# Four small sums and maxima of a two-layer graph kernel recast as fp32r products on eight cores

## The chip, the cores and the metric

The kernel runs on all 8 cores of one Trainium2 chip, in two dies of four cores. Each core works on two of the 16 graphs, and no core waits for another. The metric is the device time of the slowest core in microseconds (us), as the median of several runs.

## What is computed

The reference takes 16 graphs of 512 nodes with 256 features. Both layers begin with a layer norm and a relu, and both add their result to x.

```
h = relu(layernorm(x))
q, k, v = h Wq' + bq, h Wk' + bk, h Wv' + bv
w = adj * exp(q k');  w = w / rowsum(w);  x = x + w v
h = relu(layernorm(x))
q, k = split(h Wqk);  v = h Wv1
w_i = mask_i / 16 * dot(q_i, sum_j adj_ij * mask_j * k_j)
x = x + softmax(w over the 512 nodes)[:, None] * v
```

The second layer's softmax runs over all nodes of a graph. It needs one maximum and one sum per graph, over 128 partitions and four columns.

## The kernel before

One core holds a graph as four row tiles (T = 4) of 128 nodes, one node per partition. The 256 features are two halves of 128 (KD = 2). `first` and `second` are the two graphs of a core. The five engines each have one program, written out by hand in the order in which it runs, and they meet only through semaphores. TensorE (PE) runs the products, ScalarE (ACT) the exponentials and the high parts, VectorE (DVE) the low parts, statistics and scores, GpSimd (POOL) powers, masks and the first graph's last addition, SyncE (SP) nearly all DMAs.

Precision is kept by splitting a float32 operand into a high part, stored as F32R (fp32r, float32 with a shorter mantissa), and a low part, the rest, also in F32R. A full product is then three F32R products: high by high, high by low, low by high. A few small products are plain float32. Nearly all products are issued by the helper `accumulate`, whose matmul is line 674.

The biases of queries and keys enter the scores as a column of the values product and one scalar, the dot product of the two biases. VectorE makes that per partition (`bqbk_col`, lines 568 to 571), TensorE sums it over partitions with a float32 product against `ones` (line 872), VectorE copies it into `bias_cols` (line 584), and `v_low` adds it to `e_row` (line 458).

The second layer's scores of a graph end in `row_score` (line 488), which leaves one column of `w_log` per tile. The first graph's maximum and sum over partitions are made on VectorE (`over_partitions`) in the shadow of other work. The second graph's go over TensorE, between the last products `values2`, in these steps:

1. `log_weights_transposed` (line 838): TensorE transposes w_log, 128 x 4, to 4 x 128. It stands inside `values2_beside(first, 2)`, after three of its six products.
2. `tile_maxima` (lines 495 and 497): VectorE takes the maximum of each of the four rows and spreads it, negated, over 128 columns.
3. `maxima_to_all` (line 842): TensorE transposes that back, so every partition has the four values.
4. `maximum` (line 534): VectorE takes the least of the four.
5. `exp_w` (line 310): ScalarE takes the exponential and, in the same instruction, its sum over the columns (`w_sum`).
6. `sum_to_all` (line 846): TensorE sums w_sum over partitions, one float32 product with `ones` as stationary operand.
7. `inverse_sum` (line 538) on VectorE and `softmax` (line 315) on ScalarE give `soft`, the weights.
8. VectorE multiplies each value tile with its weight and adds it to x1 (line 664, four times), and SP stores.

TensorE's last rows are `values2(first, 1)`, `values2_beside(first, 2)`, `values2(first, 3)`, step 3, `values2(second, 0)`, step 6, `values2(second, 1)`, `(second, 2)` and `(second, 3)`. Each value tile is six products of 256 columns.

## Time and profile before

| | us |
|---|---|
| median of 3 runs | 78.07 |
| lowest and highest | 77.98, 78.45 |
| profiled execution, whole | 78.31 |
| its span, slowest core (core 4) | 76.5 |
| span of the other cores | 75.5 to 76.0 |
| TensorE busy in the span | 72.1 (94%) |
| VectorE busy | 57.0 (74%) |
| ScalarE busy | 32.3 (42%) |
| GpSimd busy | 23.8 (31%) |

The span runs from the first to the last instruction of the slowest core; the rest of the execution, 1.8 us, lies around it. Busy times of matmuls (PE) and weight loads (PEld) overlap, and the end of a matmul is modelled, so the distance from one start to the next tells more than the length of one. Lines such as L846 are lines of the kernel before.

### The profile page before, as it was taken

The page shows a single profiled execution, that of the slowest core. Times are in us where ns is not written, and L with a number is a line of the kernel's source. Part 1 is how long each engine was busy: PE and PEld are TensorE (multiplying, and loading weights), DVE is VectorE, ACT ScalarE, POOL GpSimd, SP SyncE. Part 2 cuts the span into 40 slices and gives each one's busy share as a digit, 9 for nine tenths or more (in the row PEclk, how much of TensorE's full clock was granted, in tenths as well). Part 3 has the DMA queues.
Part 4 walks back from the last instruction along what each step waited for, and adds up shares of the span by engine and source line. Part 5 has one row for each costly group of instructions (what it writes and reads, how often), then busy time and mean ns, then how long its engine had stood idle before and what let it go on. Part 6 is the DMA issues. An engine that isn't in the chain of part 4 may idle for free.

```text
span 76.5 us, 1223 instructions; the slowest of 8 cores (75.5 to 76.5 us)
## 1 busy us (share of the span) xinstructions
PE 72.1 (94%) x432; PEld 63.7 (83%) x432; DVE 57.0 (74%) x171; ACT 32.3 (42%) x62; POOL 23.8 (31%) x27
## 2 busy tenths in 40 slices
PE   4999999999899999999999999999999999999950
PEld 4997888996588899999978889998888788899940
DVE  0039869679899936999886999498988978984460
ACT  0600284658999709002569885000055051405400
POOL 4003400050299200000589999400600000126400
PEclk9999999999999999999999999999999999999999
DMA  0693089897899999900000000000000000000563
GB/s 0 194 218 140 4 242 278 285 358 142 74 152 341 293 366 412 402 21 9 0 0 0 4 0 0 0 0 0 0 0 9 0 0 0 0 4 0 206 224 118
DMA packets 3174, 8.60 MB, mean 112 GB/s; under 512 B 352, under 2 KB 992, under 8 KB 2784
## 3 DMA queue, kind: packets, MB, share of 16 engines
q1 hardware_dynamic: 2880, 8.00, 35.6%
q10 hardware_dynamic: 288, 0.52, 2.5%
q8 instruction: 3, 0.05, 0.2%
q14 instruction: 3, 0.02, 0.1%
HBM read 7.48 MB, written 1.05 MB: 111 GB/s over the span
## 4 chain that ended last, share of the span: by engine, by line
PE 69%; issue 10%; DMA 6%; DVE 4%; ACT 4%; POOL 2%; POOLq 0%
PE ps L674 65%; DMA x_in<-x 6%; PE ps L681 4%; ACT xn L268 3%; DVE st L395 2%; POOL rstd L216 1%; ACT vh L289 1%; POOL rstd L220 1%; DVE x L664 1%; DVE ve L408 0%; DVE mom L400 0%; DVE mom L405 0%; DVE nmr L422 0%; PE ps L846 0%; PE ps L842 0%
## 5 line engine op out<-in xcount | busy, mean ns | idle before, releaser
L216 POOL TENSOR_TENSOR rstd<-ve,neg_half 128x4 f32<-128x4 f32 x3 | 3.5, 1179 | 24.1 <-DVE ve L408 24.1
L232 POOL TENSOR_TENSOR adj_in<-adj_in,mask_all 128x512 f32<-128x512 f32 x8 | 10.1, 1297 | 1.0 <-DVE xn L428 1.0
L674 PE MATMUL ps<-vl,Ph 128*128 128x256 f32 x32 | 7.9, 281 | 0.0
L674 PE MATMUL ps<-vh,Ph 128*128 128x258 f32 x32 | 7.9, 282 | 0.0
L851 PE MATMUL ps<-ones 128*128 128x128 f32 x30 | 6.2, 391 | 1.1 <-POOL ones L239 1.0
L237 POOL TENSOR_TENSOR x<-sv,x 128x256 f32<-128x256 f32 x4 | 3.0, 744 | 13.6 <-ACT sv L320 13.5
L851 PEld LDWEIGHTS ps<-ones 128*128 128x128 f32 x30 | 5.8, 298 | 1.3 <-POOL ones L239 1.0
L395 DVE BATCH_NORM_STATS2 st<-x_in 128x6 f32<-128x256 f32 x8 | 2.9, 416 | 4.8 <-DMA x_in<-x 4.8
L674 PE MATMUL ps<-hTh,sTh 128*128 128x512 f32 x16 | 6.5, 405 | 0.0
L466 DVE TENSOR_TENSOR ps<-ps,adjT_in 128x512 f32<-128x512 f32 x8 | 5.4, 694 | 1.3 <-ACT ps L294 1.3
L674 PE MATMUL ps<-hTl,sTh 128*128 128x512 f32 x16 | 6.3, 396 | 0.0
L674 PEld LDWEIGHTS ps<-vh,Ph 128*128 128x128 f32 x32 | 6.1, 190 | 0.0
L674 PE MATMUL ps<-hTh,sTl 128*128 128x512 f32 x16 | 6.1, 401 | 0.0
L674 PEld LDWEIGHTS ps<-vl,Ph 128*128 128x128 f32 x32 | 6.0, 188 | 0.0
L488 DVE CUSTOM_DVE_ANT_0 w_products<-ps,adj_in,mask_scaled 128x512 f32<-128x512 f32 x8 | 5.7, 746 | 0.3 <-PE ps L674 0.2
L274 ACT ACTIVATE xn<-x,nmr,rstd 128x256 f32<-128x256 f32 x4 | 2.2, 594 | 8.7 <-DVE nmr L422 8.7
L223 POOL TENSOR_TENSOR x_in<-x_in,bv_all 128x1024 f32<-128x1024 f32 x2 | 4.8, 2412 | 3.2 <-DMA bv_all<-bv 3.2
L268 ACT ACTIVATE xn<-x_in,nmr,rstd 128x256 f32<-128x256 f32 x5 | 2.9, 595 | 6.6 <-DVE nmr L562 5.8
L294 ACT ACTIVATE ps<-ps,e_row 128x512 f32<-128x512 f32 x8 | 5.2, 661 | 1.1 <-PE ps L674 0.9
L470 DVE TENSOR_TENSOR Pl<-ps,Ph 128x512 fp32r<-128x512 f32 x8 | 5.4, 685 | 0.2
L298 ACT ACTIVATE Ph<-ps 128x512 fp32r<-128x512 f32 x8 | 4.8, 599 | 0.9 <-DVE ps L466 0.9
L289 ACT ACTIVATE vh<-ps 128x512 fp32r<-128x512 f32 x4 | 2.4, 591 | 6.2 <-PE ps L674 6.2
(149 smaller groups left out, 201.6 us busy)
## 6 DMA issues: line engine op xcount, KB each, us to landing
adj_in<-adj SPq DMA_DIRECT2D x2, 1024.0 KB, 17.9
adjT_in<-adjT SPq DMA_DIRECT2D x2, 512.0 KB, 9.7
adjT_in<-adjT SPq DMA_DIRECT2D x1, 1024.0 KB, 18.1
x_in<-x SPq DMA_DIRECT2D x1, 512.0 KB, 6.4
wqkT_sb<-wqkT SPq DMA_DIRECT2D x1, 512.0 KB, 7.4
mask_all<-nodemask SPq DMA_DIRECT2D x2, 256.0 KB, 15.6
out<-x SPq DMA_DIRECT2D x2, 256.0 KB, 2.4
out<-x SPq DMA_DIRECT2D x4, 128.0 KB, 2.0
```

What stands on the lines that cost most here:

```text
L216: nc.gpsimd.tensor_tensor(rstd[:], ve[:], neg_half[:], ALU.pow).then_inc(rstd_sem, 1)
L223: nc.gpsimd.tensor_tensor(x_in[n.number][:], x_in[n.number][:], bv_all[:].rearrange("p (o d) -> p o d", o=1).to_broadcast([P, T, D]), ALU. ...
L232: nc.gpsimd.tensor_tensor(adj_t, adj_t, mask_all[n.number][:], ALU.mult).then_inc(adjm_ready, 1)
L268: nc.scalar.activation(xn[:, t], x_in[n.number][:, t], ACT.Identity, bias=nmr1[:, t:t + 1], scale=rstd1[:, t:t + 1]).then_inc(xn_by_act, 1)
L294: nc.scalar.activation(score_bank(t), score_bank(t), ACT.Exp, bias=e_row[:, t:t + 1]).then_inc(exp_ready, 1)
L298: nc.scalar.activation(Ph[:, t], score_bank(t), ACT.Identity).then_inc(ph_ready, 1)
L395: nc.vector.bn_stats(st1[:, t], x_in[n.number][:, t]).then_inc(stats1, 1)
L466: nc.vector.tensor_tensor(score_bank(t), score_bank(t), adjT_in[n.number][:, t], ALU.mult).then_inc(p_ready, 1)
L470: nc.vector.tensor_tensor(Pl[:, t], score_bank(t), f32(Ph[:, t]), ALU.subtract).then_inc(pl_ready, 1)
L488: nc.vector.tensor_tensor_reduce(out=w_products[:, t], in0=ps[:, BANK_S2[n.number][t]], in1=adj_in[n.number][:, t], scale=mask_scaled[:, n ...
L674: mm = nc.tensor.matmul(out_ap, stationary, moving, start=begins and i == 0, stop=ends and i == len(pairs) - 1)
L851: nc.tensor.matmul(ps[:, BANK_WARM, 0:P], ones[:], ones[:], start=True, stop=True)
```

## The change

The bias scalar: `bqbk_col` is split into a high and a low column (`bqbk_parts`, F32R) by two new VectorE steps, the product with `ones` is one F32R product with two columns, and `e_row` adds both columns.

The second graph's maximum: VectorE reduces w_log to one column `w_max` in F32R. TensorE turns it into a row with an F32R product against `ident_r`, an F32R copy of the identity that GpSimd makes at the start. VectorE takes the maximum of the row, `w_top` (a row of two elements, the second zero). A product of one row of `ones` with w_top gives it to all partitions, and VectorE negates it. The product of w_max stands behind the whole of `values2(first, 2)`.

The second graph's sum: VectorE splits w_sum into a high and a low column (`w_sum_parts`), TensorE sums both over partitions in one F32R product, VectorE adds the two results, takes the reciprocal and multiplies w_exp by it. ScalarE's `softmax(second)` is gone.

TensorE's rows from the second half of `values2(first, 2)` on, before (`w_log` are the log weights):

```order
L674 MATMUL ps<-W1h,h2Tl 128x256
L838 MATMUL ps<-ident,w_log 4x128
L674 MATMUL ps<-W1h,h2Th 128x256
L674 MATMUL ps<-W1l,h2Th 128x256
L674 MATMUL ps<-W1h,h2Tl 128x256
L674 MATMUL ps<-W1h,h2Th 128x256
```

And after:

```order
L701 MATMUL ps<-W1h,h2Th 128x256
L701 MATMUL ps<-W1l,h2Th 128x256
L701 MATMUL ps<-W1h,h2Tl 128x256
L856 MATMUL ps<-ident_r,w_max 1x128
L701 MATMUL ps<-W1h,h2Th 128x256
```

The small product has moved three products later, to the border between two value tiles, and has one output row instead of four. The products at lines 842 and 846 keep their places between value tiles.

VectorE's last rows before, with what each waits for (`x_1` is the second graph's x1):

```order
L495 TENSOR_REDUCE max<-ps 4x1 [waits wlogT_psum]
L497 TENSOR_SCALAR neg_max<-ps,max 4x128 [waits max4_ready]
L534 TENSOR_REDUCE neg_max<-ps 128x1 [waits max_psum]
L538 RECIPROCAL w_inv<-ps 128x1 [waits sum_psum]
L664 SCALAR_TENSOR_TENSOR x_1<-ps,soft,x_1 128x256 [waits v2_psum1,soft_ready]
```

And after:

```order
L502 TENSOR_REDUCE w_max<-w_log 128x1 [waits w_ready]
L507 TENSOR_REDUCE w_top<-ps 1x1 [waits wmaxT_psum,row_consts]
L543 TENSOR_SCALAR neg_max<-ps 128x1 [waits max_psum]
L547 CAST w_sum_parts<-w_sum 128x1 [waits wexp_ready]
L549 TENSOR_TENSOR w_sum_parts<-w_sum,w_sum_parts 128x1 [waits sum_parts]
L554 TENSOR_REDUCE w_total<-ps 128x1 [waits sum_psum]
L556 RECIPROCAL w_inv<-w_total 128x1 [waits total_ready]
L558 TENSOR_SCALAR soft<-w_exp,w_inv 128x4 [waits winv_ready]
L691 SCALAR_TENSOR_TENSOR x_1<-ps,soft,x_1 128x256 [waits v2_psum1,soft_ready]
```

Where four small steps stood ahead of the last four, eight stand now. Two of them come between ScalarE's exponential and the sum product.

The diff, without the declarations of tiles and semaphores:

```diff
-        bias_cols = sb("bias_cols", [P, KD + 1])
-        sbias, bqbk = bias_cols[:, 0:KD], bias_cols[:, KD:KD + 1]
+        bias_cols = sb("bias_cols", [P, KD + 2])
+        sbias, bqbk_high, bqbk_low = bias_cols[:, 0:KD], bias_cols[:, KD:KD + 1], bias_cols[:, KD + 1:KD + 2]
...
                                     pattern=[[-1, P]], channel_multiplier=1).then_inc(const_ready, 1)
+            nc.gpsimd.memset(w_top[:].bitcast(F32), 0.0).then_inc(row_consts, 1)
+            pool.wait_ge(const_ready, 3)
+            nc.gpsimd.tensor_copy(ident_r[:], ident[:]).then_inc(row_consts, 1)
             for half, part in enumerate(HALVES):
...
             softmax_v(first, T - 1)
-            softmax(second)
         @block.vector
...
                                         ).then_inc(vl_ready, 1)
-                nc.vector.tensor_scalar(e_row[:, tiles], ps[:, banks, D], bqbk, None, ALU.add).then_inc(e_ready, 1)
+                nc.vector.tensor_scalar(e_row[:, tiles], ps[:, banks, D], bqbk_high, bqbk_low, ALU.add, ALU.add
+                                        ).then_inc(e_ready, 1)
             def weigh(n, t):
...
                                                ).then_inc(w_ready, 1)
-            def tile_maxima(n):
-                dve.wait_ge(wlogT_psum, 1)
-                nc.vector.tensor_reduce(max4[:], small(n, 0, P)[0:T], AX_X, ALU.max).then_inc(max4_ready, 1)
-                dve.wait_ge(max4_ready, 2)
-                nc.vector.tensor_scalar(neg_max4[:], small(n, 0, P)[0:T], max4[:], -1.0, ALU.max, ALU.mult
-                                        ).then_inc(negmax4_ready, 1)
+            def partition_maxima(n):
+                dve.wait_ge(w_ready, n.count(T, T))
+                nc.vector.tensor_reduce(w_max[:], w_log[n.number][:], AX_X, ALU.max).then_inc(wmax_ready, 1)
+
+            def top(n):
+                dve.wait_ge(row_consts, 2)
+                dve.wait_ge(wmaxT_psum, 1)
+                nc.vector.tensor_reduce(w_top[:, 0:1], small(n, 0, P)[0:1], AX_X, ALU.max).then_inc(wtop_ready, 1)
             def over_partitions(tile_value, number, op, finish, done):
...
                                 winv_ready)
-            def maximum(n):
+            def negated_maximum(n):
                 dve.wait_ge(max_psum, 1)
-                nc.vector.tensor_reduce(neg_max[:], small(n, MAX_COL, T), AX_X, ALU.min).then_inc(negmax_ready, 1)
-
-            def inverse_sum(n):
+                nc.vector.tensor_scalar(neg_max[:], small(n, MAX_COL, 1), -1.0, None, ALU.mult).then_inc(negmax_ready, 1)
+
+            def partition_sums(n):
+                dve.wait_ge(wexp_ready, n.count(1, 1))
+                nc.vector.tensor_copy(w_sum_parts[:, 0:1], w_sum[:]).then_inc(sum_parts, 1)
+                dve.wait_ge(sum_parts, 1)
+                nc.vector.tensor_tensor(w_sum_parts[:, 1:2], w_sum[:], f32(w_sum_parts[:, 0:1]), ALU.subtract
+                                        ).then_inc(sum_parts, 1)
+
+            def inverse_sum_softmax(n):
                 dve.wait_ge(sum_psum, 1)
-                nc.vector.reciprocal(w_inv[:], small(n, SUM_COL, 1)).then_inc(winv_ready, 1)
+                nc.vector.tensor_reduce(w_total[:], small(n, SUM_COL, 2), AX_X, ALU.add).then_inc(total_ready, 1)
+                dve.wait_ge(total_ready, 1)
+                nc.vector.reciprocal(w_inv[:], w_total[:]).then_inc(winv_ready, 1)
+                dve.wait_ge(winv_ready, P // 32 + n.number)
+                nc.vector.tensor_scalar(soft[n.number][:], w_exp[:], w_inv[:], None, ALU.mult).then_inc(soft_ready, 1)
             nc.vector.memset(Wvl[:, :, D:VC].bitcast(F32), 0.0)
...
                                            in1=bqbk_1[:], op0=ALU.mult, op1=ALU.add).then_inc(bqbk_ready, 1)
+            dve.wait_ge(bqbk_ready, 2)
+            nc.vector.tensor_copy(bqbk_parts[:, 0:1], bqbk_col[:]).then_inc(bqbk_ready, 1)
+            dve.wait_ge(bqbk_ready, 3)
+            nc.vector.tensor_tensor(bqbk_parts[:, 1:2], bqbk_col[:], f32(bqbk_parts[:, 0:1]), ALU.subtract
+                                    ).then_inc(bqbk_ready, 1)
             for k in range(KD):
...
             dve.wait_ge(bias_psum, 1)
-            nc.vector.tensor_copy(bias_cols[:], ps[:, BANK_BIAS, 0:KD + 1]).then_inc(bias_ready, 1)
+            nc.vector.tensor_copy(bias_cols[:], ps[:, BANK_BIAS, 0:KD + 2]).then_inc(bias_ready, 1)
             dve.wait_ge(wvh_ready, 1)
...
                 row_score(second, t)
-            tile_maxima(second)
-            maximum(second)
-            inverse_sum(second)
+            partition_maxima(second)
+            top(second)
+            negated_maximum(second)
+            partition_sums(second)
+            inverse_sum_softmax(second)
             dve.wait_ge(soft_ready, second.count(1, 1))
...
                                                                  (hl[:, q, rows_t], W1h[:, q]))]).then_inc(v2_psum[n.number], 1)
-            def values2_beside(n, t, between):
-                rows_t = slice(t * P, (t + 1) * P)
-                hh, hl = h2T[n.number]
-                for q in range(KD):
-                    mm = accumulate(v2_tile(n, t), [(hh[:, q, rows_t], W1h[:, q]), (hh[:, q, rows_t], W1l[:, q]),
-                                                    (hl[:, q, rows_t], W1h[:, q])], begins=q == 0, ends=q == KD - 1)
-                    if q == 0:
-                        between()
-                mm.then_inc(v2_psum[n.number], 1)
-
-            def log_weights_transposed(n):
-                pe.wait_ge(w_ready, n.count(T, T))
-                nc.tensor.transpose(small(n, 0, P)[0:T], w_log[n.number][:], ident[:]).then_inc(wlogT_psum, 1)
-
-            def maxima_to_all(n):
-                pe.wait_ge(negmax4_ready, 1)
-                nc.tensor.transpose(small(n, MAX_COL, T), neg_max4[:], ident[0:T, 0:T]).then_inc(max_psum, 1)
+            def partition_maxima_in_row(n):
+                pe.wait_ge(row_consts, 2)
+                pe.wait_ge(wmax_ready, 1)
+                nc.tensor.matmul(small(n, 0, P)[0:1], w_max[:], ident_r[:], start=True, stop=True).then_inc(wmaxT_psum, 1)
+
+            def maximum_to_all(n):
+                pe.wait_ge(wtop_ready, 1)
+                nc.tensor.matmul(small(n, MAX_COL, 2), ones[0:1].bitcast(F32R), w_top[:], start=True, stop=True).then_inc(max_psum, 1)
             def sum_to_all(n):
-                pe.wait_ge(wexp_ready, n.count(1, 1))
-                nc.tensor.matmul(small(n, SUM_COL, 1), ones[:], w_sum[:], start=True, stop=True).then_inc(sum_psum, 1)
+                pe.wait_ge(sum_parts, 2)
+                nc.tensor.matmul(small(n, SUM_COL, 2), ones[:].bitcast(F32R), w_sum_parts[:], start=True, stop=True
+                                 ).then_inc(sum_psum, 1)
             def warm_up(times):
...
             score_bias(1)
-            pe.wait_ge(bqbk_ready, 2)
-            nc.tensor.matmul(ps[:, BANK_BIAS, KD:KD + 1], ones[:], bqbk_col[:], start=True, stop=True
+            pe.wait_ge(bqbk_ready, 4)
+            nc.tensor.matmul(ps[:, BANK_BIAS, KD:KD + 2], ones[:].bitcast(F32R), bqbk_parts[:], start=True, stop=True
                              ).then_inc(bias_psum, 1)
...
             values2(first, 1)
-            values2_beside(first, 2, lambda: log_weights_transposed(second))
+            values2(first, 2)
+            partition_maxima_in_row(second)
             values2(first, 3)
-            maxima_to_all(second)
+            maximum_to_all(second)
             values2(second, 0)
```

## Rows read from the trace of the kernel before

**Rows 1.** The page: its head, and its chain that ended last.

```profile
span 76.5 us, 1223 instructions; the slowest of 8 cores (75.5 to 76.5 us)
...
PE 69%; issue 10%; DMA 6%; DVE 4%; ACT 4%; POOL 2%; POOLq 0%
```

**Rows 2.** Busy time by stretch: from:to, length, then each engine's busy us, clock.

```profile
20.60:73.70 53.10, 53.06 (x328) 47.11 (x328) 43.15 (x120) 22.72 (x46) 20.21 (x16) 1.00 0.25 82
```

**Rows 3.** Timeline, first 15 us: start, length (us), engine, line, operation [idle before].

```profile
0.99 5.29 PEld L851 LDWEIGHTS ps<-ones 128*128 128x128 f32 x26 [0.99 <-POOL ones L239]
...
6.64 0.71 POOL L220 TENSOR_TENSOR rstd<-ve,neg_half 128x2 f32<-128x2 f32 x1 [4.98 <-DVE ve L408]
...
9.53 0.22 DVE L570 SCALAR_TENSOR_TENSOR bqbk_col<-wq_sb,bqbk 128x1 f32<-128x1 f32 x1
...
10.04 0.75 DVE L574 TENSOR_TENSOR M0l<-ps,M0h 128x256 fp32r<-128x256 f32 x2 [0.29 <-ACT M0h L331]
...
10.84 0.36 PE L872 MATMUL ps<-bqbk_col,ones 128*128 128x1 f32 x2
...
11.31 0.47 PE L674 MATMUL ps<-hTh,M0h 128*128 128x512 f32 x1
...
12.40 0.15 DVE L579 CAST Wvh<-ps 128x2 fp32r<-128x2 f32 x1
...
12.59 0.16 DVE L581 TENSOR_TENSOR Wvl<-ps,Wvh 128x2 fp32r<-128x2 f32 x1
...
14.08 1.41 DVE L395 BATCH_NORM_STATS2 st<-x_in 128x6 f32<-128x256 f32 x4 [0.66 <-DMA x_in<-x]
```

**Rows 4.** Timeline of TensorE's products, 68.8 to 71.6 us.

```profile
68.79 0.27 PE L674 MATMUL ps<-W1h,h2Tl 128*128 128x256 f32 x1
68.91 0.27 PE L838 MATMUL ps<-ident,w_log 128*4 128x128 f32 x1
...
69.14 0.28 PE L674 MATMUL ps<-W1l,h2Th 128*128 128x256 f32 x1
...
69.96 0.28 PE L674 MATMUL ps<-W1h,h2Tl 128*128 128x256 f32 x1
70.17 0.22 PE L842 MATMUL ps<-ident,neg_max 4*128 4x4 f32 x1
...
70.55 0.28 PE L674 MATMUL ps<-W1l,hTh 128*128 128x256 f32 x1
...
71.02 0.28 PE L674 MATMUL ps<-W1h,hTl 128*128 128x256 f32 x1
71.13 0.32 PE L846 MATMUL ps<-w_sum,ones 128*128 128x1 f32 x2
...
71.51 0.28 PE L674 MATMUL ps<-W1l,hTh 128*128 128x256 f32 x1
```

**Rows 5.** Timeline of VectorE and ScalarE, 69.2 to 74.2 us.

```profile
69.21 0.28 DVE L495 TENSOR_REDUCE max<-ps 4x1 f32<-4x128 f32 x1 [0.41 <-PE ps L838]
...
69.53 0.34 DVE L497 TENSOR_SCALAR neg_max<-ps,max 4x128 f32<-4x128 f32 x1
...
70.43 0.16 DVE L534 TENSOR_REDUCE neg_max<-ps 128x1 f32<-128x4 f32 x1 [0.56 <-PE ps L842]
...
70.63 0.30 ACT L310 ACTIVATE w_exp<-w_log,neg_max 128x4 f32<-128x4 f32 x1 [0.52 <-DVE neg_max L534]
...
70.83 0.19 ACT L310 ACTIVATION_READ_ACCUMULATOR w_exp<-w_log,neg_max 128x1 f32 x1
...
71.49 0.17 DVE L538 RECIPROCAL w_inv<-ps 128x1 f32<-128x1 f32 x1 [0.90 <-PE ps L846]
...
71.69 0.30 ACT L315 ACTIVATE soft<-w_exp,w_inv 128x4 f32<-128x4 f32 x1 [0.31 <-DVE w_inv L538]
...
72.02 1.48 DVE L664 SCALAR_TENSOR_TENSOR x<-ps,soft,x 128x256 f32<-128x256 f32 x3 [0.37 <-ACT soft L315]
...
73.72 0.48 DVE L664 SCALAR_TENSOR_TENSOR x<-ps,soft,x 128x256 f32<-128x256 f32 x1 [0.22 <-PE ps L674]
```

More of the change, by code:

```diff
@@ L89, in graph_layers_kernel @@
         bqbk_1, bqbk_col = sb("bqbk_1", [P, 1]), sb("bqbk_col", [P, 1])
+        bqbk_parts, ident_r = sb("bqbk_parts", [P, 2], F32R), sb("ident_r", [P, P], F32R)
+        w_sum_parts, w_total = sb("w_sum_parts", [P, 2], F32R), sb("w_total", [P, 1])
+        w_top, w_max = sb("w_top", [1, 2], F32R), sb("w_max", [P, 1], F32R)
         wvT_sb, wqkT_sb, wv1_sb = sb("wvT_sb", [P, KD, D]), sb("wqkT_sb", [P, 2 * KD, D]), sb("wv1_sb", [P, KD, D])
@@ L124, in graph_layers_kernel @@
         w_log = [sb(f"w_log{i}", [P, T]) for i in range(B)]
-        max4, neg_max4, neg_max = sb("max4", [T, 1]), sb("neg_max4", [T, P]), sb("neg_max", [P, 1])
+        neg_max = sb("neg_max", [P, 1])
         fold, spread = sb("fold", [P, 6]), sb("spread", [P, 32])
@@ L136, in graph_layers_kernel @@
         wv_landed, wv1_landed, bv_landed = sem("wv_landed"), sem("wv1_landed"), sem("bv_landed")
+        row_consts, sum_parts, total_ready = sem("row_consts"), sem("sum_parts"), sem("total_ready")
         ones_ready, const_ready, v_ones = sem("ones_ready"), sem("const_ready"), sem("v_ones")
@@ L163, in graph_layers_kernel @@
         adjm_ready, s2_psum, w_ready = sem("adjm_ready"), sem("s2_psum"), sem("w_ready")
-        wlogT_psum, fold_done = sem("wlogT_psum"), sem("fold_done")
-        max4_ready, negmax4_ready = sem("max4_ready"), sem("negmax4_ready")
+        wmaxT_psum, fold_done = sem("wmaxT_psum"), sem("fold_done")
+        max4_ready, wmax_ready, wtop_ready = sem("max4_ready"), sem("wmax_ready"), sem("wtop_ready")
         max_psum, negmax_ready, wexp_ready = sem("max_psum"), sem("negmax_ready"), sem("wexp_ready")
```

## The prediction

> **What bounds the kernel now.** I read the page's first part and its chain first. The chain that ended last is mostly TensorE (PE 69%), and almost all of that is the shared matmul line L674 [rows 1]. The table by stretches then shows where: from 20.60 to 73.70 us TensorE is busy 53.06 of 53.10 us at a granted clock of 1.00, which is the upper level, 2.4 GHz [rows 2]. So in that stretch whatever is added to TensorE's own queue, or makes its queue stand still, is added to the end, and work of the other engines costs nothing until TensorE waits for it. Ahead of it the order is set elsewhere: VectorE's statistics of the second graph start at 14.08 us after 0.66 us idle, released by the transfer of x_in [rows 3]. What TensorE does before 14 us is not on that path. Last I read the tail, row by row for TensorE [rows 4], then for VectorE and ScalarE [rows 5], because the second softmax sits there between the last products.
>
> In the tail TensorE starts a product of 256 columns every 0.117 us (69.14 to 69.96 is seven steps, 0.82 us) [rows 4]. Counting starts against that step gives what each small product costs: the transpose L838 stands in 68.79 to 69.14, three steps with it, so it costs one, 0.12 us. L842 stands in 69.96 to 70.55, 0.59 us where two steps are due: 0.36 us. L846 stands in 71.02 to 71.51, 0.49 us for two steps: 0.26 us, and it is recorded as two passes [rows 4]. After the last product VectorE has one row left, L664 at 73.72, 0.22 us idle ahead of it and released by TensorE [rows 5]: VectorE has only 0.22 us of slack in the tail.
>
> **The change part by part.**
>
> *Bias scalar (L872, now F32R, in parts).* VectorE gets two one-column steps behind L570. L570 starts at 9.53 and takes 0.22, so the first starts near 9.77; the nearest pair of the same kind, L579 and L581, starts 0.19 us apart, so the second starts near 9.96 and the M0l step that stands at 10.04 moves by 0.1 us at the most [rows 3]. TensorE doesn't ask for M0l before 11.3, so that is hidden. On TensorE the product goes from two passes to one; it ends now at 11.20 and the next product starts at 11.31 [rows 3]. At most some 0.1 us is won there, and it is lost again at the wait for x_in at 14.08, which is the cover. Without that cover it would count as -0.1. The e_row step takes two column scalars instead of one, four times, at the same shape: 0. Total 0.
>
> *GpSimd's memset and copy of ident.* GpSimd idles 4.98 us ahead of L220 [rows 3], and neither stands before the constants that SP's and ScalarE's queues wait for. A copy of 128 columns would have to take nearly 5 us to delay anything. 0. No DMA is moved past any wait.
>
> *Row of maxima (L838 to the new product).* VectorE first reduces w_log over four columns. L838 started at 68.91, so w_log was ready by then; the reduction, 0.16 us as L534 [rows 5], is done at 69.07 and TensorE, which now comes to the product behind a whole value tile, is there at 68.79 plus four steps, 69.26. No wait, slack about 0.15. The product has one stationary column and 128 moving ones, as L838 had four and 128: 0.12 us, that is 0 net. Bounds: nothing less than 0 (a product of 256 columns takes the same step); above, the warm-up's fp32 passes of 128 columns, 26 loads in 5.29 us, 0.20 each [rows 3], which would be +0.09. I take 0, as L838 is nearer in place and shape. VectorE's maximum of the row follows 0.30 us behind the product's start, as L495 behind L838: 69.56, 0.28 long, 69.84. Before, neg_max4 was done at 69.53 + 0.34 = 69.87 [rows 5]. Moving the product later is thus paid by leaving out L497.
>
> *Maximum to all (L842 to a product with one row).* Still a stationary of few partitions and all 128 columns, between full products. I take L842's 0.36, net 0; below, -0.24, if what was slow was the transpose of four rows and one step of 0.12 is enough. Then L534's place is taken by a one-column step, 70.43 as before; ScalarE's exponential at 70.63 and its sum at 70.83, done 71.02 [rows 5].
>
> *Sum over partitions in two parts.* This is the term that counts. Before, TensorE loaded L846 as soon as ScalarE was done: the product stands at 71.13, one step behind 71.02, so no wait showed. Now VectorE stands between: copy at 71.05, the subtraction 0.19 later at 71.24 as L579 to L581 [rows 3], done at 71.40, 0.05 to TensorE, 0.05 for the load, product at 71.50: 0.37 us later than 71.13. Queued behind it are all products of value tiles 1 to 3 of the second graph, which the end waits for. One pass falls away, half of L846's 0.26: -0.13. Net +0.24 us. Bounds of the pair: one step alone (0.16 instead of 0.35), net +0.05; 0.32 a step, as L495 to L497 [rows 5], and 0.28 for the last, net +0.49. I take 0.19 a step, since L579 and L581 are this very operation pair.
>
> A page bears on this. The Trainium skill, VectorE: DVE Perf Modes, "The TRN2 errata — SBUF-src ops pay a fixed extra latency per instruction", gives 58 cycles plus the elements at 0.96 GHz for such a step, an estimate of 0.06 us; the pair would take 0.12 and the sum would be near +0.0. The 0.19 between L579 and L581 speaks against it [rows 3]. The Trainium skill, FP8 and Floating Point Precision, "TensorE Precision Notes", counts four passes for true FP32; three quarters of L846 would then fall away, 0.20, and the sum would be +0.17. The trace records two passes.
>
> *Weights on VectorE.* Product 71.50; the reduction of the two sums about 0.25 behind, as L534 behind L842: 71.75; the reciprocal 0.19 on, 71.94; soft 72.13; the first L664 at 72.32 instead of 72.02. ScalarE's L315 with 0.30 us goes. Four L664 follow at 0.50 (1.48 us for three, the last 0.48) [rows 5]: the fourth could start at 73.82. TensorE's end has moved to 73.72 + 0.24 = 73.96, so TensorE still releases it, with 0.14 us left. The last stores move along.
>
> **Sum.** 0 + 0 + 0 + 0 + 0.24 = +0.24 us. The profiled execution took 78.31 us in all, with a span of 76.5 on its slowest core; that makes 78.55. It is 0.24 above the median of 78.07, so for the median I say 78.3. About 1% (0.8 us) is what a measurement of this kernel can tell from no change, so this is a forecast of no change with a small loss inside it.
>
> **The rivals.**
> 1. *The pair of steps is nearly free*: the second overlaps the first and the sum product waits only 0.16: +0.05, median 78.1. For it: small steps that don't depend on each other follow closely on this engine. Against: here the second waits for the first by semaphore, as L581 does. The page's 58 cycles would land here as well, by its own figure.
> 2. *The one-row product doesn't stall TensorE*: it takes one step, the product starts at 70.08, VectorE at 70.34, ScalarE is done at 70.93, the sum product stands at 71.41, and the next but one at 71.66 instead of 71.51: +0.15, median 78.2. For it: L838 with four columns had no stall. Against: L842's few rows are what the new product shares.
> 3. *Slower: VectorE becomes the end.* If each dependent small step takes 0.32 us, as L495 to L497, the subtraction starts at 71.37, the sum product at 71.76, reduction 72.01, reciprocal 72.33, soft 72.65, L664 at 72.97 and the fourth at 74.47: +0.75. With the row product at the warm-up's 0.20 it is +0.84, median 78.9. It decides once the first L664 starts less than 1.50 us ahead of TensorE's end (later than 72.46 by my sum); from there VectorE sets the end. Against: one-column steps are recorded at 0.15 to 0.17.
> 4. *The change doesn't do what it says*: the F32R products still run as two passes. Then -0.13 is not had: +0.37, median 78.4.
>
> **How the numbers follow.** Forecast (+0.1 to +0.35) 50%; rival 1, 17%; rival 2, 15%; rival 4, 8%; rival 3, 5%; the remaining 5% is a shift ahead of 20 us that I don't see, of either sign. All but rival 3 and part of the rest are within 1%: same 0.93; slower 0.05; faster 0.02, since no term reaches -0.8 us. The three times before lie between 77.98 and 78.45, so the range takes 77.9 at the low end (rival 1 less the spread) and 78.8 at the high end (rival 4 plus the spread, short of rival 3).
>
> **What would show it.** Right: between the last product of the tile before the sum product and the next, a gap of about 0.4 us on TensorE, which starts at the exponential's end and is ended by VectorE's subtraction; one record instead of two for the sum and bias products; the row product near 69.3 with no wait; the last L664 still released by TensorE. The forecast is wrong if TensorE shows no wait ahead of the sum product, if the last L664 follows directly on the one before it with no idle time, if the one-row product stands 0.12 behind its predecessor, or if the statistics at 14.08 have moved.

## The result and the profile after

The changed kernel takes 78.31 us against 78.07, the medians of 21 runs each; the ratio is 1.0033, 95% interval 1.0019 to 1.0048. By the ratio that is 0.26 us (0.15 to 0.37) more. The forecast was 78.3. In some executions a core or a die takes longer; every ratio here goes by the others, and the table below by medians over the eight cores, since core 0 took 78.0 us in the profiled execution of sum_part_alone and 78.3 in that of full_rows_sum_before, late already ahead of the tail.

The profiled execution of the changed kernel has its slowest span on core 1, that of before on core 4. The head and the chain that ended last, from its page:

```profile
span 76.5 us, 1228 instructions; the slowest of 8 cores (76.0 to 76.5 us)
...
PE 84%; DMA 8%; DVE 1%; issue 1%; POOL 1%; ACT 1%; ACTq 0%; POOLq 0%
```

The span is the same 76.5 us as before, although the change costs time. The slowest core of each execution is the one that was late already by then: TensorE begins the second graph's transposes at 20.57 us on core 4 before, at 20.18 on core 1 after, and between 19.55 and 20.57 over the eight cores of the execution before. A loss of 0.3 us can't be read from one span. What can be read is a stretch that has no transfer at its start. I take it from the first product of value tile 2 of the first graph (`values2(first, 2)`). From there to the start of the last product it is 4.84 to 4.86 us on the eight cores before and 5.15 to 5.17 after. Between the second graph's transposes and its start both kernels need 47.9 to 48.0.

The first 15 us of the changed kernel (timeline; the lines answer to [rows 3]):

```profile
1.70 0.29 POOL L251 CAST ident_r<-ident 128x128 fp32r<-128x128 f32 x1
...
8.67 0.15 DVE L593 CAST bqbk_parts<-bqbk_col 128x1 fp32r<-128x1 f32 x1
8.86 0.16 DVE L595 TENSOR_TENSOR bqbk_parts<-bqbk_col,bqbk_parts 128x1 fp32r<-128x1 f32 x1
...
9.90 1.03 PE L719 MATMUL ps<-ident,xn 128*128 128x128 f32 x8
...
11.13 0.25 PE L891 MATMUL ps<-bqbk_parts,ones 128*128 128x2 f32 x1
...
11.60 0.47 PE L701 MATMUL ps<-hTh,M0h 128*128 128x512 f32 x1 [0.22 <-ACT hTh L286]
...
13.62 1.07 DVE L401 BATCH_NORM_STATS2 st<-x_in 128x6 f32<-128x256 f32 x3
```

The two rows of the kernel before that they are compared with, beside those in [rows 3]:

```profile
9.61 1.03 PE L692 MATMUL ps<-ident,xn 128*128 128x128 f32 x8
...
10.57 1.09 ACT L279 ACTIVATE hTh<-ps 128x512 fp32r<-128x512 f32 x2 [0.29 <-PE ps L692]
```

GpSimd's copy of ident takes 0.29 us at 1.70. VectorE's two new steps start 0.19 us apart, as L579 and L581 did. The bias product is one record at 11.13, the next product stands at 11.60, which is 1.70 us behind the first transpose at 9.90. Before, it was 9.61 to 11.31, 1.70 as well. What releases it is now in plain sight, ScalarE's high part of h (hTh). In the kernel before, the first of the two hTh steps ends at 11.17, 0.14 us ahead of the product at 11.31, so the same step fits there. And the statistics at 13.62 have no idle time ahead of them here: x_in was there already. In the execution before, core 4 alone shows a wait for it. From the first graph's first transpose to the second's it is 10.96 us on that core, and 10.26 to 10.47 on the seven others before and all eight after, so the wait is a matter of that core and execution and not of the change.

The tail of the changed kernel (timeline; the lines answer to [rows 4, 5]):

```profile
68.68 0.28 PE L701 MATMUL ps<-W1h,h2Tl 128*128 128x256 f32 x1
...
68.80 0.22 PE L856 MATMUL ps<-ident_r,w_max 128*1 128x128 f32 x1
...
69.03 0.28 PE L701 MATMUL ps<-W1l,h2Th 128*128 128x256 f32 x1
...
69.13 0.28 DVE L507 TENSOR_REDUCE w_top<-ps 1x1 fp32r<-1x128 f32 x1 [0.59 <-PE ps L856]
...
69.50 0.28 PE L701 MATMUL ps<-W1h,h2Tl 128*128 128x256 f32 x1
...
69.71 0.27 PE L860 MATMUL ps<-w_top,ones 1*128 1x2 f32 x1
...
70.01 0.16 DVE L543 TENSOR_SCALAR neg_max<-ps 128x1 f32<-128x1 f32 x1 [0.60 <-PE ps L860]
70.13 0.28 PE L701 MATMUL ps<-W1l,hTh 128*128 128x256 f32 x1
...
70.41 0.19 ACT L317 ACTIVATION_READ_ACCUMULATOR w_exp<-w_log,neg_max 128x1 f32 x1
...
70.60 0.28 PE L701 MATMUL ps<-W1h,hTl 128*128 128x256 f32 x1
70.63 0.15 DVE L547 CAST w_sum_parts<-w_sum 128x1 fp32r<-128x1 f32 x1 [0.46 <-ACT w_exp L317]
70.82 0.16 DVE L549 TENSOR_TENSOR w_sum_parts<-w_sum,w_sum_parts 128x1 fp32r<-128x1 f32 x1
...
71.03 0.27 PE L864 MATMUL ps<-w_sum_parts,ones 128*128 128x2 f32 x1 [0.15 <-DVE w_sum_parts L549]
71.04 0.73 POOL L241 TENSOR_TENSOR x<-sv,x 128x256 f32<-128x256 f32 x1 [0.69 <-ACT sv L327]
...
71.34 0.16 DVE L554 TENSOR_REDUCE w_total<-ps 128x1 f32<-128x2 f32 x1 [0.36 <-PE ps L864]
71.36 0.28 PE L701 MATMUL ps<-W1l,hTh 128*128 128x256 f32 x1
...
71.53 0.16 DVE L556 RECIPROCAL w_inv<-w_total 128x1 f32<-128x1 f32 x1
...
71.73 0.23 DVE L558 TENSOR_SCALAR soft<-w_exp,w_inv 128x4 f32<-128x4 f32 x1
...
72.00 1.35 DVE L691 SCALAR_TENSOR_TENSOR x<-ps,soft,x 128x256 f32<-128x256 f32 x3
...
73.57 0.48 DVE L691 SCALAR_TENSOR_TENSOR x<-ps,soft,x 128x256 f32<-128x256 f32 x1 [0.22 <-PE ps L701]
```

Counted against steps of 0.117 us as in the prediction, the row product L856 costs 0.12 (68.68 to 69.03, three steps with it). The one-row product L860 costs 0.40 (69.50 to 70.13, 0.63 for two steps), 0.04 more than L842. The sum product L864 costs 0.53 (70.60 to 71.36, 0.76 for two), 0.27 more than L846. Between the product at 70.60 and L864 stand ScalarE's end at 70.60, VectorE's copy at 70.63 and its subtraction at 70.82, done at 70.98. The last L691 has 0.22 us of idle time ahead of it and is released by TensorE, exactly as before.

### The profile page after: what moved, and what is told of

The parts are those of the page before. It is cut to its first block, busy times and chain, and to the rows that moved or that the text cites. A ratio compares the mean times of both kernels' runs of the same rounds, so it can differ in the third digit from the quotient of the medians.

```text
span 76.5 us, 1228 instructions; the slowest of 8 cores (76.0 to 76.5 us)
## 1 busy us (share of the span) xinstructions
PE 70.9 (93%) x430; PEld 63.0 (82%) x430; DVE 58.0 (76%) x177; ACT 32.0 (42%) x61; POOL 24.0 (31%) x29
## 4 chain that ended last, share of the span: by engine, by line
PE 84%; DMA 8%; DVE 1%; issue 1%; POOL 1%; ACT 1%; ACTq 0%; POOLq 0%
PE ps L701 79%; DMA wq_sb<-wq_cols 8%; PE ps L708 3%; PE ps L719 1%; ACT hTh L286 1%; DVE x L691 1%; ACTq L47 0%; POOL ident L247 0%; PE ps L864 0%; PE ps L860 0%; POOL ones L243 0%; DVE w_sum_parts L549 0%; DVE neg_max L543 0%; DVE w_sum_parts L547 0%; POOL ident L244 0%
## 5 line engine op out<-in xcount | busy, mean ns | idle before, releaser
L870 PE MATMUL ps<-ones 128*128 128x128 f32 x30 | 5.3, 360 | 1.0 <-POOL ones L243 1.0
L870 PEld LDWEIGHTS ps<-ones 128*128 128x128 f32 x30 | 5.2, 272 | 1.0 <-POOL ones L243 1.0
```

The costliest lines, as they stand in the source:

```text
L870: nc.tensor.matmul(ps[:, BANK_WARM, 0:P], ones[:], ones[:], start=True, stop=True)
```

## The experiments

Theory A: the loss is TensorE's wait for VectorE's two steps. Rival B: it is the maximum's products, above all the one with a single row. Rival C: it lies ahead of 20 us, in the bias part. All kernels are the changed one or the one before, with an edit of which the main lines are shown. Each ratio is to the kernel before, timed beside it.

This table puts them together. The three middle columns are medians over the eight cores of the profiled execution, worked out from the starts in their timelines. They begin at the first product of value tile 2 and go to the start of the last product, to the end of VectorE's last step, and to the end of the span. Over the cores the first two spread by at most 0.03 us, the third by 0.1 to 0.6. The last stores lie between VectorE's end and the span's end.

| kernel | last product | VectorE's end | span's end | ratio to before (95%) |
|---|---|---|---|---|
| before | 4.85 | 5.65 | 7.98 | |
| after | 5.16 | 5.96 | 8.33 | 1.0033 (1.0019 to 1.0048) |
| sum_as_before | 4.89 | 5.69 | 8.06 | 0.9991 (0.9965 to 1.0018) |
| sum_part_alone | 5.13 | 5.92 | 8.26 | 1.0052 (1.0025 to 1.0079) |
| bias_alone | 4.85 | 5.65 | 8.02 | 1.0001 (0.9974 to 1.0027) |
| one_part | 4.97 | 5.77 | 8.17 | 1.0027 (1.0003 to 1.0050) |
| four_steps | 5.96 | 6.75 | 9.13 | 1.0163 (1.0119 to 1.0207) |
| four_steps_pool_held | 5.54 | 6.35 | 8.86 | 1.0108 (1.0067 to 1.0149) |
| sum_three_later | 4.81 | 5.61 | 8.29 | 1.0042 (1.0021 to 1.0064) |
| later_two_queues | 4.81 | 5.61 | 8.31 | 1.0053 (1.0029 to 1.0077) |
| max_full_rows | 5.01 | 5.80 | 8.19 | 1.0011 (0.9985 to 1.0036) |
| full_rows_sum_before | 4.75 | 5.55 | 7.94 | 1.0011 (0.9979 to 1.0043) |
| full_rows_one_later | 4.62 | 5.41 | 7.80 | 0.9982 (0.9948 to 1.0016) |
| full_rows_again | 4.61 | 5.41 | 7.81 | 0.9963 (0.9932 to 0.9994) |

The difference in the span's end, divided by 78, lies inside the interval of every ratio (after: 0.35 us, 1.0045; four_steps: 1.15, 1.0147). So the tail accounts for the times within what was measured. Each interval is 0.2 to 0.7 us wide, so the stretches tell more than the ratios.

**The sum's wait, taken away and alone.** `sum_as_before` is the changed kernel with the old sum and ScalarE's softmax:

```diff
             def sum_to_all(n):
-                pe.wait_ge(sum_parts, 2)
-                nc.tensor.matmul(small(n, SUM_COL, 2), ones[:].bitcast(F32R), w_sum_parts[:], start=True, stop=True
+                pe.wait_ge(wexp_ready, n.count(1, 1))
+                nc.tensor.matmul(small(n, SUM_COL, 1), ones[:], w_sum[:], start=True, stop=True
                                  ).then_inc(sum_psum, 1)
...
-            partition_sums(second)
-            inverse_sum_softmax(second)
+            inverse_sum(second)
```

> The changed kernel with the old sum: one float32 product straight behind ScalarE, reciprocal, ScalarE's softmax. Measured on the stretch from the first product of the first graph's value tile 2 to the last product's start (4.84 us before, 5.16 after). Theory A, TensorE waits for VectorE's two steps ahead of the sum product: the stretch falls to about 4.88 (0.04 is left of the one-row product), ratio to before about 1.000. Rival B, the loss sits in the maximum's products: it stays at 5.1, ratio about 1.003. Rival C, the loss lies ahead of 20 us, in the bias part: the stretch falls but the ratio stays at 1.003.

Measured: 4.89, and a ratio of 0.9991. `sum_part_alone` is the converse, the kernel before with `partition_sums` and `inverse_sum_softmax`:

> The kernel before with only the sum in two parts and the weights scaled on VectorE. Theory A: stretch about 4.84 + 0.27 = 5.11 us, ratio about 1.0035, a wait of some 0.4 us between the products around the sum product. Rivals B and C: stretch about 4.84 or less (one pass saved: 4.71), ratio 1.000 or 0.998.

Measured: 5.13 and 1.0052. The rows around the sum product there (core 0):

```profile
72.24 0.28 PE L687 MATMUL ps<-W1h,hTl 128*128 128x256 f32 x1
72.67 0.27 PE L859 MATMUL ps<-w_sum_parts,ones 128*128 128x2 f32 x1 [0.15 <-DVE w_sum_parts L541]
...
73.01 0.28 PE L687 MATMUL ps<-W1l,hTh 128*128 128x256 f32 x1
```

The wait of 0.43 us is there, and the product costs 0.54. The interval of this ratio lies above 1, that of sum_as_before holds 1. Theory A stands. Of the 0.31 us in the tail, 0.27 goes with the sum part and 0.04 stays with the maximum.

**The bias part alone.** The kernel before with the split of `bqbk_col`, the one-pass product and the wider `e_row` step:

> The kernel before with only the bias scalar in two parts. The tail is that of before, 4.85 us. From the first transpose of the first h to the first product of the scores' projection it is 1.70 us before and after; the prediction had the saved pass give up to 0.1 there and lose it at x_in. If ScalarE's high part of h sets that start, it is 1.70 here too and the product is one record; ratio 1.000. If two more VectorE steps or the wait on them delay TensorE, it is 1.8 or more.

Measured: the tail is that of before, the ratio is 1.0001, the product is one record, and the first product of the projection stands 1.71 us behind the first transpose (9.56 to 11.27 on core 4). Rival C is out. The saved pass is lost at once, at ScalarE's hTh, which releases that product.

**The price of a step.** One step less:

```diff
                 nc.vector.tensor_copy(w_sum_parts[:, 0:1], w_sum[:]).then_inc(sum_parts, 1)
-                dve.wait_ge(sum_parts, 1)
-                nc.vector.tensor_tensor(w_sum_parts[:, 1:2], w_sum[:], f32(w_sum_parts[:, 0:1]), ALU.subtract
-                                        ).then_inc(sum_parts, 1)
...
-                pe.wait_ge(sum_parts, 2)
+                pe.wait_ge(sum_parts, 1)
```

> The changed kernel without the second part of the sum: VectorE only copies w_sum, the low part is a constant zero, so the sum keeps only the precision of one fp32r number. If each of the two steps is paid for at its 0.19 us start to start, the sum product costs 0.34 instead of 0.53, the stretch is 4.97 and the ratio 1.001. If the price were the product's own or the change of engines, not the number of steps, it stays at 5.1.

Its tail (timeline of TensorE and VectorE):

```profile
70.71 0.28 PE L699 MATMUL ps<-W1h,hTl 128*128 128x256 f32 x1
70.74 0.15 DVE L548 CAST w_sum_parts<-w_sum 128x1 fp32r<-128x1 f32 x1 [0.46 <-ACT w_exp L318]
...
70.95 0.27 PE L862 MATMUL ps<-w_sum_parts,ones 128*128 128x2 f32 x1
...
71.28 0.28 PE L699 MATMUL ps<-W1l,hTh 128*128 128x256 f32 x1
```

The sum product costs 70.71 to 71.28 less two steps, 0.34, and the stretch is 4.97, both as expected. Then two steps more:

```diff
+                for i in range(3):
+                    if i > 0:
+                        dve.wait_ge(sum_parts, i)
+                    nc.vector.tensor_copy(w_sum_parts[:, 0:1], w_sum[:]).then_inc(sum_parts, 1)
-                nc.vector.tensor_copy(w_sum_parts[:, 0:1], w_sum[:]).then_inc(sum_parts, 1)
-                dve.wait_ge(sum_parts, 1)
+                dve.wait_ge(sum_parts, 3)
                 nc.vector.tensor_tensor(w_sum_parts[:, 1:2], w_sum[:], f32(w_sum_parts[:, 0:1]), ALU.subtract
```

> The changed kernel with two more copies of w_sum ahead of the subtraction, each waiting for the one before it: the suspected cost doubled. At 0.19 us a step the sum product costs 0.53 + 0.38 = 0.91, the stretch from the first product of value tile 2 to the last product's start is 5.54 (5.16 with two steps, 4.97 with one), and the time is 0.7 us over that of before, ratio 1.009. If something else than the wait cost the time in the changed kernel, the ratio stays near 1.003 to 1.005.

This missed: 5.96 instead of 5.54, ratio 1.0163. The timeline of VectorE and GpSimd shows where the other 0.42 us went:

```profile
71.23 0.53 DVE L550 CAST w_sum_parts<-w_sum 128x1 fp32r<-128x1 f32 x3 [0.46 <-ACT w_exp L317]
71.64 0.72 POOL L241 TENSOR_TENSOR x<-sv,x 128x256 f32<-128x256 f32 x1 [0.69 <-ACT sv L327]
71.79 0.58 DVE L552 TENSOR_TENSOR w_sum_parts<-w_sum,w_sum_parts 128x1 fp32r<-128x1 f32 x1
```

The copies keep their pace, but the subtraction takes 0.58 us instead of 0.16. It ends at 72.37, and GpSimd's addition for the first graph ends at 72.36. The theory formed from it: VectorE's subtraction, which has two operands in SBUF, stands still while GpSimd adds. The test holds GpSimd's last addition back:

```diff
                 pool.wait_ge(sv_ready, t + 1)
+                if t == T - 1:
+                    pool.wait_ge(sum_psum, 1)
```

> The kernel with four steps ahead of the sum product, and GpSimd's last addition (the first graph's tile 3) held back until the sum product is done. With four steps the subtraction took 0.58 us instead of 0.16, from 71.79 to 72.37, and GpSimd's addition ran from 71.64 to 72.36. If an instruction of VectorE with two operands in SBUF stands still while GpSimd adds, the subtraction is 0.16 again here, the stretch 5.54 instead of 5.96, the ratio 1.009 instead of 1.016. If the subtraction is slow because it is the fifth short step in a row, or for its wait, it stays at 0.58 and 5.96.

```profile
71.55 0.16 DVE L554 TENSOR_TENSOR w_sum_parts<-w_sum,w_sum_parts 128x1 fp32r<-128x1 f32 x1
...
72.18 0.74 POOL L243 TENSOR_TENSOR x<-sv,x 128x256 f32<-128x256 f32 x1 [1.48 <-PE ps L869]
...
72.47 0.48 DVE L563 TENSOR_SCALAR soft<-w_exp,w_inv 128x4 f32<-128x4 f32 x1
```

The subtraction is 0.16 again, the stretch 5.54, the ratio 1.0108. The addition now meets another VectorE step, the scaling of the weights, and that one takes 0.48 instead of 0.23 and ends 0.03 us behind it. The third copy in four_steps, which GpSimd's addition overlapped, kept its pace. The Trainium skill, GPSIMD Engine Reference, "1. Specifications", says that GpSimd shares its SBUF interfaces with VectorE and that instructions of VectorE with two SBUF inputs, or in a two-port mode, contend with it. The trace agrees for the subtraction, which has two inputs in SBUF: 0.58 us beside the addition and 0.16 without it. Whether the scaling falls under one of the two conditions no run here shows.

**The sum product three products later.** It moves into the middle of a value tile:

```diff
-            sum_to_all(second)
-            values2(second, 1)
+            values2_beside(second, 1, lambda: sum_to_all(second))
```

> The changed kernel with the sum product three products later, in the middle of a value tile, so that VectorE's two steps lie beside 0.35 us of products. Theory A: no wait is left and the product costs one step, stretch 5.16 - 0.41 = 4.75 us. But the weights come no earlier, and VectorE's four last steps then end the kernel: the last L664 step follows the third with no idle time, and only about half of the 0.4 is won, ratio to before 1.000 to 1.002. Rival, VectorE has slack enough: the whole 0.4 is won, ratio 0.998. Rival B: the stretch stays above 5.1.

The stretch is 4.81 instead of the 4.75 expected: TensorE hardly waits any more, but the product costs 0.17 to 0.19 us instead of one step. VectorE's last four steps are one piece without idle time:

```profile
72.69 1.71 DVE L691 SCALAR_TENSOR_TENSOR x<-ps,soft,x 128x256 f32<-128x256 f32 x4
```

The steps start at 72.69, 73.09, 73.48 and 73.91. The fourth stands 0.31 us behind the start of TensorE's last product at 73.60, and that distance is 0.32 in the changed kernel (73.25 to 73.57). So VectorE is at its limit here, but TensorE's end still fits it as well.

The cover works on TensorE, and VectorE's end comes the whole 0.35 us sooner, 5.61 instead of 5.96, where about half was expected. The time missed the expectation the other way: the ratio is 1.0042, its interval above the 1.000 to 1.002 expected. In place of 2.37 us, 2.68 pass from VectorE's end to the span's end. The busy share of the DMA engines from 72 to 78 us, in 40 slices of 0.15 us, of the changed kernel (core 1, stretch from 68.09) and of this one (core 7, from 68.78):

```profile
DMA  0000696100059999997598200000000000000000
```

```profile
DMA  9920000028930000799999999830000000000000
```

In the first the stores leave a gap ahead of the last one (the 75); in the second they form one block. Both blocks begin near 5.6 us into the stretch and end between 7.1 and 7.4. Two causes could make it: SyncE issues one store behind the other, or the transfers queue. SyncE's last issue in sum_three_later:

```profile
74.44 0.45 SPq L204 DMA_DIRECT2D out<-x  x1
```

It begins 0.04 us behind VectorE's end at 74.40 and takes 0.45 us. So SyncE was hardly late, and the 0.15 us that the next expectation allows for it were not there to win: at most the issue itself could be shorter. The next kernel gave the last store to ScalarE's queue:

```diff
-            for tiles in slice(0, 2), slice(2, 3), slice(3, 4):
+            for tiles in slice(0, 2), slice(2, 3):
                 sp.wait_ge(y_by_dve, tiles.stop)
                 stores = store(second, tiles)
-            sp.wait_ge(stored, stores * DMA)
+            sp.wait_ge(stored, (stores + 1) * DMA)
...
             softmax_v(first, T - 1)
+            act.wait_ge(y_by_dve, T)
+            nc.scalar.dma_start(out_rows[second.number, :, T - 1:T], x1[second.number][:, T - 1:T]).then_inc(stored, DMA)
```

> The kernel with the sum product three products later, and its last store issued by ScalarE instead of SyncE. There, VectorE's last four steps followed each other at 0.43 us, VectorE ended 0.35 us sooner than in the changed kernel (5.61 against 5.96), and 2.68 instead of 2.37 us passed from its end to the end of the span. If SyncE's own issue of one store behind the other holds the last one up, 0.15 of the 0.31 comes back: 2.53, ratio to before 1.002. If the transfers crowd each other it stays at 2.68, 1.004.

VectorE's last step ends at 74.50 there, and the store is issued at once:

```profile
74.53 0.35 ACTq L397 DMA_DIRECT2D out<-x  x1
```

The issue is 0.03 us behind VectorE and takes 0.35 us instead of 0.45, and yet 2.70 us pass to the end. My theory of SyncE's issue falls. What is left is that the transfers themselves end no sooner. What the three kernels have in common is the time at which the weights are ready: the first of VectorE's last four steps starts 3.91 us into the stretch in the changed kernel, 3.91 and 3.90 in these two, and the ends are 8.33, 8.29 and 8.31; before it was 3.47 and 7.98. Over all the kernels of the table the span ends 4.3 to 4.6 us behind that start. This fits a second limit: the first of the last stores, of two tiles, goes out with VectorE's second step, and so follows the weights. TensorE's end and the weights would then bind the changed kernel at nearly the same point. Covering TensorE's wait alone won nothing; the weights alone were not moved, and which resource holds the transfers is open.

**The product with few rows.** `w_top` gets 128 rows, zero but for the first:

```diff
-        w_top, w_max = sb("w_top", [1, 2], F32R), sb("w_max", [P, 1], F32R)
+        w_top, w_max = sb("w_top", [P, 2], F32R), sb("w_max", [P, 1], F32R)
...
-                nc.tensor.matmul(small(n, MAX_COL, 2), ones[0:1].bitcast(F32R), w_top[:], start=True, stop=True
+                nc.tensor.matmul(small(n, MAX_COL, 2), ones[:].bitcast(F32R), w_top[:], start=True, stop=True
                                  ).then_inc(max_psum, 1)
```

> The changed kernel with w_top as 128 rows, all but the first zero, so that the product that spreads the maximum uses all rows. If the 0.40 us which the one-row product costs comes from its few rows, it costs 0.12 here, its start moves from 0.21 to 0.12 us behind the product before it, and the whole chain behind it moves 0.09 forward; TensorE gives the rest back by waiting longer for the sum's two parts: stretch 5.07 us, ratio to before 1.002. If it comes from the wait for VectorE or from the small moving operand, nothing changes: 5.16, 1.003.

Its products and loads (PEld), and below them the load of the one-row product in the changed kernel:

```profile
69.61 0.28 PE L701 MATMUL ps<-W1h,h2Tl 128*128 128x256 f32 x1
69.61 0.19 PEld L860 LDWEIGHTS ps<-w_top,ones 128*128 128x128 f32 x1
69.73 0.17 PE L860 MATMUL ps<-w_top,ones 128*128 128x2 f32 x1
...
69.96 0.28 PE L701 MATMUL ps<-W1l,hTh 128*128 128x256 f32 x1
...
69.96 0.16 DVE L543 TENSOR_SCALAR neg_max<-ps 128x1 f32<-128x1 f32 x1 [0.45 <-PE ps L860]
```

```profile
69.71 0.18 PEld L860 LDWEIGHTS ps<-w_top,ones 1*128 1x128 f32 x1
```

With 128 rows the load starts at 69.61, a whole step ahead of the product, and the product costs 0.12. With one row it starts at 69.71, 0.21 us behind the start of the product before (69.50), though w_top was ready at 69.41; product and load start together, and so do those of the next product, at 69.91. That costs 0.40. The stretch fell to 5.01, more than the 5.07 expected, because VectorE now follows the product 0.23 us behind its start (L543 at 69.96) and not 0.30; its row is 0.17 us long against 0.27. The Trainium skill, TensorE: Matmul & The Clock Gate, "Step-by-step: what each phase is for", says that a load is pulled ahead of running products if its row groups don't conflict or it goes to the background buffer; the trace has the load a step ahead with all rows (69.61) and not with one (69.71). Why it isn't with one row, no run here shows.

**A version with a shorter tail than both.** The edits of max_full_rows and sum_as_before together, all rows for the maximum and the old float32 sum:

> The changed kernel with the maximum spread by a product over all 128 rows and the old float32 sum. Over the cores, from the first product of value tile 2 to the last product's start it is 4.85 us before, 5.16 after, 4.89 with the old sum alone. If the one-row product's 0.39 falls to 0.11 and the chain behind it, which is 0.09 earlier, makes TensorE wait about 0.1 for ScalarE's exponential, the stretch is 4.71, VectorE's end 5.51 behind its start, and the ratio to before 0.998: faster than both kernels. If the sum's wait takes all of it back, 4.80 and 0.999.

The stretch is 4.75, 0.04 more than the 4.71 in which a wait of 0.1 us for ScalarE was counted. The ratio, 1.0011, can't tell it from before, nor from the 0.998 expected. Then the sum product one product later, behind the first of the six of value tile 1:

```diff
-            sum_to_all(second)
-            values2(second, 1)
+            values2_beside(second, 1, 1, lambda: sum_to_all(second))
```

> The maximum spread over all 128 rows and the old float32 sum, with the sum product one product later, behind the first product of value tile 1. The 0.1 us that TensorE waited there for ScalarE is then covered: stretch 4.65 against 4.75 at the old place and 4.85 before; the weights are ready as early as there, 3.37 behind the stretch's start, and VectorE's last step is still released by TensorE. The ratio to before is 0.998, faster than both kernels, though the interval may reach 1. If the float32 product in the middle of an accumulation costs more than between tiles, 4.75 and 0.999.

```profile
70.93 0.28 PE L697 MATMUL ps<-W1h,hTh 128*128 128x256 f32 x1
71.05 0.32 PE L870 MATMUL ps<-w_sum,ones 128*128 128x1 f32 x2
...
71.42 0.28 PE L697 MATMUL ps<-W1h,hTl 128*128 128x256 f32 x1
```

The sum costs 0.26 again (70.93 to 71.42 less two steps), the stretch is 4.62, and the span's end moves to 7.80, 0.18 us ahead of before. Since the interval reached 1, it was timed once more:

> The same kernel as full_rows_one_later once more, for the interval of its time: its stretch of 4.62 against 4.85 is 0.23 us, 0.3%, and its first ratio 0.998 had an interval that reached 1. If the tail sets the time, the ratio is 0.997 again; if the gain is lost at the stores, 1.000.

The ratio is 0.9963, interval 0.9932 to 0.9994. This second interval lies just under 1, the first didn't, so the gain is small and barely shown by the times. The two ratios together put it about 0.2 us under the kernel before and about 0.45 under the changed one. The changed kernel was not timed directly against it; that comparison goes by the ratios of both to before and by the tails, 7.80 against 8.33.

## Why the prediction was right

- *What bounds the kernel.* TensorE from 20.6 us on: shown for what the change did. Where TensorE's end alone was moved, in sum_three_later, the time did not follow, since the stores were held by something else.
- *Bias scalar, 0.* The size was right. The cover was named wrong. It was not x_in at 14.08: of the eight cores before, only core 4 waited for it, and after the statistics stood at 13.62 with no idle time ahead. The prediction had named moved statistics as a sign that it was wrong. They moved, by the missing wait, while the bias part cost nothing, so the sign was badly chosen. The cover is ScalarE's hTh, behind which the next product stands 1.70 us after the transposes in both kernels.
- *GpSimd, 0.* Right; the copy took 0.29 us.
- *Row of maxima, 0.* Right on TensorE: 0.12, and no wait. VectorE followed 0.33 us behind the product's start, not 0.30.
- *Maximum to all, 0 (bounds down to -0.24).* It cost 0.40 instead of 0.36, and VectorE started 0.30 behind it instead of 0.26. The stall was indeed that of few rows, so rival 2 fell; with 128 rows the product cost 0.12, the single step which that rival had named.
- *Sum in two parts, +0.24.* Right in place and mechanism, as sum_as_before and sum_part_alone showed; the size was 0.27. Two terms were off and nearly cancelled, which is luck. The product started 0.43 us behind the one before it, where 0.48 was worked out, since load and product start together after a wait. And the second pass is worth less than the 0.13 taken: from the product's start to the next but one it is 0.33 us with one pass and 0.38 with two. The step of VectorE is 0.19, and one_part and four_steps_pool_held show it as a slope: 4.97, 5.16 and 5.54 with one, two and four steps. Rival 1 (a pair nearly free) fell with it, and with it the estimate of 0.06 us a step from the Trainium skill, VectorE: DVE Perf Modes, "The TRN2 errata — SBUF-src ops pay a fixed extra latency per instruction": the trace has 0.19. The estimate from the Trainium skill, FP8 and Floating Point Precision, "TensorE Precision Notes", four passes of which three fall away, went too far as well: it gave 0.20 us for the passes saved, and in place it was 0.05.
- *Weights on VectorE.* The first L691 was to follow the sum product at 0.82 us; it was 0.97 (the reduction 0.31 behind instead of 0.25, and 0.23 for the scaling). The slack held all the same, because it had been misread. The 1.48 us for three steps in [rows 5] hold a wait: the third starts at 73.02, right behind the last product of its tile, while the first two start 0.40 us apart. In sum_three_later the fourth starts 1.22 us behind the first and not 1.50. So the weights could have come 0.5 us later in the kernel before, and 0.35 in the changed one, before VectorE held the last step; the 0.22 of idle time is not that slack. What the prediction did not have is that the last stores seem to follow the weights: in the three kernels with the first step at 3.91 us or so the end lay at 8.29 to 8.33, though TensorE's last product came 0.35 us sooner in two of them.
- *Rivals 3 and 4.* VectorE did not become the end, and F32R runs as one record. In sum_three_later VectorE came to its limit, but by the later weights against a shorter TensorE queue, not by the 0.32 us a step that rival 3 names.
- *The sum.* +0.24 worked out, 0.31 in the tail, 0.26 (0.15 to 0.37) in the time. Of the 0.31, 0.27 is the term named and 0.04 the one-row product, which was taken at 0.

## What to carry to other kernels

When a product in a full TensorE queue is made cheaper by preparing its operand on another engine, compare the pass saved (0.05 us here) with the handover that is put in front of the queue (0.32 here). Placing the product later covers the wait on TensorE, but look first at what hangs on its result: here the weights came no sooner and the time stayed. For a small product between full ones, try it with all 128 rows, zeros included; here it took the one-row product from 0.40 to 0.12 us.

## What the runs showed of the hardware

- A product with 1 or 4 rows between full ones cost 0.40 and 0.36 us; with 128 rows in place of the one it cost 0.12. The load of the one-row product started 0.21 us behind the product before it, that of the full one together with it.
- A float32 product with one column is recorded as two passes, an F32R one with two columns as a single pass; from its start to the next product but one it was 0.38 and 0.33 us.
- A one-column subtraction on VectorE took 0.58 us instead of 0.16 beside an addition of GpSimd that ended with it, and the scaling of the weights 0.48 instead of 0.23. In the changed kernel the subtraction is done at 70.98 and GpSimd starts at 71.04: by the same reading 0.06 us more would have caught it.
- The span ended 2.37 us behind VectorE where the transfers left a gap ahead of the last store, and 2.7 where the three last stores formed one block, on one queue or on two.
